# Attention scores and query features as 32-row products in four row tiles, instead of 96 stacked rows

## What was changed

The stacked tiles `q_st` and `k_st` and their copies are gone. `hi` and `lo` exist once per layer. A score is three products over 32 rows, for four heads at a time: head i of the four has rows 32i to 32i+31, so the four go to the four row tiles of the array and to four banks. Query features do the same for two heads. Where maxima are needed, a fourth product with one row adds them, from a tile of its own that is filled by 8 DMAs; where they are not, TensorE doesn't wait for that row. The two slots of a step now wait for one and the same exponential.

```diff
-            def score(it, n):
-                u, kt, s = n // SLOTS, n % SLOTS // 2, n % 2
-                half, g = divmod(u, HG)
-                if n >= BANKS:
-                    pe.wait_ge(exp_done, it * NS + n - BANKS + 1)
-                if half == 0 and n % SLOTS == 0:
-                    for j in (2 * g, 2 * g + 1):
-                        pe.wait_ge(stacked[0][j], it * TILE_DMAS + TILE_DMAS)
-                for i in range(2):
-                    h = G * g + 2 * s + i
-                    mm = pe.matmul(ps[:, 2 * (n % BANKS) + i, :], k_st[0:STACK + 1, h, kt * P:kt * P + P],
-                                   q_st[0:STACK + 1, h, half * HALF:half * HALF + HALF], start=True, stop=True)
-                mm.then_inc(score_mm, 1)
+            def scores(it, m, with_max):
+                u, kt = divmod(m, TT)
                 half, g = divmod(u, HG)
+                keys, queries = slice(kt * P, kt * P + P), slice(half * HALF, half * HALF + HALF)
+                if m:
+                    pe.wait_ge(exp_done, it * NS + 2 * m - 1)
+
+                def bank(i):
+                    return ps[:, 2 * ((2 * m + i // 2) % BANKS) + i % 2, :]
+
+                if with_max:
+                    for i in range(G):
+                        pe.matmul(bank(i), ones_r[D * i:D * i + 1, :], max_rows[D * i:D * i + 1, g, queries],
+                                  start=True, stop=False)
+                for part, (k, q) in enumerate(((hi0, hi0), (lo0, hi0), (hi0, lo0))):
+                    for i in range(G):
+                        rows = slice(D * i, D * i + D)
+                        mm = pe.matmul(bank(i), k[rows, 2 * g, keys], q[rows, 2 * g + 1, queries],
+                                       start=part == 0 and not with_max, stop=part == 2)
+                        if part == 2 and i % 2:
+                            mm.then_inc(score_mm, 1)
...
+            def attention(it, with_max):
+                pe.wait_ge(v_done[0], it * 4 + 4)
+                scores(it, 0, with_max)
+                pe.wait_ge(gate_done, it + 1)
+                scores(it, 1, with_max)
+                for m in range(NS // 2):
+                    if m + 2 < NS // 2:
+                        scores(it, m + 2, with_max)
+                    values(it, 2 * m)
...
                 with pe.If(skip == 0):
                     pe.wait_ge(v_done[0], it * 4 + 4)
                     row_maxima(it)
+                    pe.wait_ge(max_row, it * 16 * H + 16 * H)
+                    attention(it, True)
                 with pe.Else():
                     pe.sem_inc(max_mm, H * TT)
                     pe.sem_inc(max_t_mm, 1)
-                pe.wait_ge(max_row, it * 16 + 16)
...
+                    attention(it, False)
...
-                for j in (2, 3):
-                    pe.wait_ge(stacked[1][j], it * TILE_DMAS + TILE_DMAS)
...
                 def query_features(n):
                     u, j = divmod(n, G)
                     half, g = divmod(u, HG)
                     if n >= 2:
-                        pe.wait_ge(qf_done, it * 2 * H + n - 1)
-                    pe.matmul(ps[:, n % 2, :], pst_q[:, :], q_st[0:STACK, G * g + j, half * HALF:half * HALF + HALF],
-                              start=True, stop=True).then_inc(qf_mm, 1)
+                        pe.wait_ge(qf_done, it * 2 * H + n)
+                    for part, (f, q) in enumerate(((pj_hi, hi1), (pj_lo, hi1), (pj_hi, lo1))):
+                        for i in range(2):
+                            rows = slice(D * (j + i), D * (j + i) + D)
+                            mm = pe.matmul(ps[:, i, :], f[rows, :], q[rows, HG + g, half * HALF:half * HALF + HALF],
+                                           start=part == 0, stop=part == 2)
+                            if part == 2:
+                                mm.then_inc(qf_mm, 1)
```

More of the change, by code:

```diff
@@ L43 @@
 GROUP = 8
-STACK = 3 * D
 EPS = 1e-5
@@ L61 @@
 SUMS = 2 * len(DVE_SUMS)
-TILE_DMAS = 3 * G * 16
 STORES = 3 * 16
@@ L136, in images @@
         bpv_sb = sb("bpv_sb", [P, KC])
-        pst_q = sb("pst_q", [STACK, NF], F32R)
+        pj_hi = sb("pj_hi", [P, NF], F32R)
+        pj_lo = sb("pj_lo", [P, NF], F32R)
         pk_hi = sb("pk_hi", [P, G * NF], F32R)
@@ L143, in images @@
         xn_hi = sb("xn_hi", [P, KC, T], F32R)
[L144 to L147, removed]
+        hi0 = sb("hi0", [P, 2 * HG, T], F32R)
+        lo0 = sb("lo0", [P, 2 * HG, T], F32R)
+        hi1 = sb("hi1", [P, 2 * HG, T], F32R)
+        lo1 = sb("lo1", [P, 2 * HG, T], F32R)
+        ones_r = sb("ones_r", [P, P], F32R)
+        max_rows = sb("max_rows", [P, HG, T], F32R)
+        neg_mx = sb("neg_mx", [H * TT, P], F32R)
         v_sb = sb("v_sb", [P, TT, C])
@@ L163, in images @@
         pj = t_tok[:, 0, 0:NF]
-        pj_hi, pj_lo = (t_tok[:, i, 0:NF].bitcast(F32R) for i in (1, 2))
         ln_tok = t_sb[:].rearrange("p k n -> p (k n)").rearrange("p (t c) -> p t c", t=TT)
@@ L168, in images @@
         mx = rec[:, 0:P]
-        neg_mx = probs[0:H * TT, 1, HALF:HALF + P].bitcast(F32R)
         ctx_sb = h_sb[:, 0, 0:HALF].rearrange("p (j n) -> p j n", n=NF)
@@ L190, in images @@
         xn_rounded = sem("xn_rounded")
-        ones_row = sem("ones_row")
+        ones_ready = sem("ones_ready")
         tiny_ready = sem("tiny_ready")
@@ L213, in images @@
         v_done = [sem("v0_done"), sem("v1_done")]
-        stacked = [[sem(f"stacked{la}{j}") for j in range(2 * HG)] for la in range(2)]
         sq_done = sem("sq_done")
@@ L251, in images @@
         qf_mm = sem("qf_mm")
-        q_stack_free = sem("q_stack_free")
         qf_done = sem("qf_done")
@@ L285, in _ @@
             pool.dma_start(x_sb, x_rows[0]).then_inc(x_in, 16)
-            pool.memset(k_st[STACK:STACK + 1, :, :].bitcast(F32), 1.0).then_inc(ones_row, 1)
+            pool.memset(ones_r[:].bitcast(F32), 1.0).then_inc(ones_ready, 1)
             def for_residual(it):
@@ L299, in row_of_maxima @@
                 pool.sem_inc(x_turn, 1)
-                pool.dma_start(q_st[STACK:STACK + 1, :, :].rearrange("o h (q n) -> o (h q) n", n=P).bitcast(F32),
-                               neg_mx.bitcast(F32)).then_inc(max_row, 16)
+                for g in range(HG):
+                    for i in range(G):
+                        h = G * g + i
+                        pool.dma_start(max_rows[D * i:D * i + 1, g, :].rearrange("o (q n) -> o q n", n=P).bitcast(F32),
+                                       neg_mx[h * TT:h * TT + TT, :].bitcast(F32)).then_inc(max_row, 16)
             with pool.Fori(0, B - 1) as it:
@@ L321, in _, with back @@
                 sp.dma_start(dst, src).then_inc(weights_in, 16)
[L322 to L339, removed]
-                for j in (2, 3):
[L341 to L348, removed]
+            def back(it):
                 sp.wait_ge(t3_done, it * 4 + 4)
@@ L355, in back @@
                 sp.dma_start(gates[:, bass.ds(it * TT * E, TT * E)], g_sb[:]).then_inc(stored, 16)
-            over_images(sp, front, back)
+            with sp.Fori(0, B) as it:
+                back(it)
             sp.wait_ge(stored, (B + 1) * STORES)
@@ L363, in _ @@
             pe.wait_ge(consts_in, 5 * 16)
+            pe.wait_ge(ones_ready, 1)
             products = [[(a, b, kc) for a, b in ((w_hi, xn_hi), (w_lo, xn_hi), (w_hi, xn_lo)) for kc in range(KC)]
@@ L449, in row_maxima @@
                     h, qt = divmod(n, TT)
-                    if n % (G * TT) == 0:
-                        for j in range(n // (G * TT) * 2, n // (G * TT) * 2 + 2):
-                            pe.wait_ge(stacked[0][j], it * TILE_DMAS + TILE_DMAS)
+                    g, rows = h // G, slice(D * (h % G), D * (h % G) + D)
                     if n >= 2:
@@ L455, in row_maxima @@
                     for half in range(2):
-                        mm = pe.matmul(ps[:, 2 * (n % 2) + half, :], q_st[0:STACK, h, qt * P:qt * P + P],
-                                       k_st[0:STACK, h, half * HALF:half * HALF + HALF], start=True, stop=True)
+                        for i, (q, k) in enumerate(((hi0, hi0), (lo0, hi0), (hi0, lo0))):
+                            mm = pe.matmul(ps[:, 2 * (n % 2) + half, :], q[rows, 2 * g + 1, qt * P:qt * P + P],
+                                           k[rows, 2 * g, half * HALF:half * HALF + HALF], start=i == 0, stop=i == 2)
                     mm.then_inc(max_mm, 1)
@@ L533, in norm_to_channels @@
                     mm.then_inc(ln_t_mm[0], 1)
+            def attention(it, with_max):
[7 more added lines that the diff above has]
+                    values(it, 2 * m)
+                    if m == NS // 2 - TT + 3:
+                        pe.wait_ge(h_done, it * UNITS + 3)
+                        project_heads(0, 0, 7)
+                    if m == NS // 2 - TT + 5:
+                        pe.wait_ge(t_done, it * 4 + 1)
+                        project_heads(0, 1, 7)
             def back(it, ahead):
@@ L602, in key_features @@
                     for g in range(HG):
```

(32 more changed lines are left out.)

## What the kernel has to compute

```python
# layer 0, after a group norm
q, k, v = jnp.split(qkv, 3, axis=1)                    # 8 heads, 32 channels each
weight = jnp.einsum('bct,bcs->bts', q * scale, k * scale)
weight = jax.nn.softmax(weight, axis=-1)
h = jnp.einsum('bts,bcs->bct', weight, v)
# layer 1, after a layer norm
q_prime = jnp.exp(jnp.einsum('bhnd,fd->bhnf', q, proj))   # proj: 128 features x 32
k_prime = jnp.exp(jnp.einsum('bhnd,fd->bhnf', k, proj))
context = jnp.einsum('bhmf,bhmd->bhfd', k_prime, v)
out = jnp.einsum('bhnf,bhfd->bhnd', q_prime, context) * D_inv[..., None]
```

## Where the time went without the edit

| what | value |
|---|---|
| median of 3 runs | 1824.89 us |
| span of the profiled execution | 1818.9 us |
| TensorE products (PE) busy | 1486.1 us, 82% |
| TensorE weight loads (PEld) busy | 861.9 us, 47% |
| VectorE (DVE) busy | 1118.1 us, 61% |
| ScalarE (ACT) busy | 930.5 us, 51% |
| scores, line 473 | 1024 products, 326.5 us busy |
| exponentials of the scores, line 783 | 512, 490.6 us busy, mean 1034 ns |
| values, line 507 | 2048 products, 277.5 us busy |
| the DMA queue of SyncE and the other hardware ones (q1) | 52624 packets, 106.88 MB |

### Profiler output for the unedited kernel

How to read it: one execution, slowest core, us unless ns; L and a number is a source line. 1 busy time by engine, 2 the same in 40 slices (tenths; PEclk the granted TensorE clock), 3 DMA queues, 4 the chain that set the end, 5 groups by cost and what they waited for, 6 DMA issues and landing times. The chain is left out here.

```text
span 1818.9 us, 26737 instructions
## 1 busy us (share of the span) xinstructions
PE 1486.1 (82%) x9140; PEld 861.9 (47%) x9140; DVE 1118.1 (61%) x1897; ACT 930.5 (51%) x1234; POOL 60.0 (3%) x61
## 2 busy tenths in 40 slices
PE   4898979897999799998989798979999999611144
PEld 3336643565347533663366535653476337411124
DVE  4677638754775567664866477547765774477622
ACT  3674558464855476465736474648545854300001
POOL 1000000000000000000000000000000000000240
PEclk9899989998999899998999899989999999855556
DMA  5403440046003700352024500460037103110329
GB/s 138 105 1 78 107 122 1 24 108 174 1 24 85 173 25 2 93 124 89 1 56 110 140 1 24 105 177 1 24 70 169 43 1 70 47 62 0 115 39 365
DMA packets 62271, 140.80 MB, mean 77 GB/s; under 512 B 12816, under 2 KB 33040, under 8 KB 62096
## 3 DMA queue, kind: packets, MB, share of 16 engines
q1 hardware_dynamic: 52624, 106.88, 23.8%
q0 software_dynamic: 9472, 31.72, 5.4%
HBM read 35.80 MB, written 27.00 MB: 35 GB/s over the span
## 5 line engine op out<-in xcount | busy, mean ns | idle before, releaser
L783 ACT ACTIVATE probs<-ps 128x1024 f32<-128x1024 f32 x512 | 490.6, 1034 | 181.7 <-PE ps L473 178.2
L473 PE MATMUL ps<-q_st,k_st 97*128 97x512 f32 x1024 | 326.5, 444 | 51.1 <-issue 44.3
L473 PEld LDWEIGHTS ps<-q_st,k_st 97*128 97x128 f32 x1024 | 182.9, 198 | 282.7 <-ACT probs L783 179.5
L1121 DVE TENSOR_TENSOR dacc<-dacc,probs 128x1024 f32<-128x1024 f32 x256 | 296.5, 1217 | 5.0 <-ACT probs L783 5.0
L507 PE MATMUL ps<-probs,v_sb 128*32 128x512 f32 x2048 | 277.5, 613 | 0.0
L1090 DVE RECIPROCAL rec<-ps 128x512 f32<-128x512 f32 x32 | 107.5, 3358 | 154.3 <-PE ps L487 154.3
L1436 ACT ACTIVATE t_out<-rps 128x512 f32<-128x512 f32 x16 | 8.9, 595 | 221.4 <-PE rps L1424 200.5
L1118 DVE TENSOR_TENSOR dacc<-probs 128x1024 f32<-128x1024 f32 x64 | 73.8, 1195 | 77.0 <-ACT probs L783 77.0
L507 PEld LDWEIGHTS ps<-probs,v_sb 128*32 128x32 f32 x2048 | 48.0, 109 | 109.9 <-issue 79.6
L834 ACT ACTIVATE probs<-ps 128x1024 f32<-128x1024 f32 x64 | 65.6, 1025 | 59.0 <-PE ps L604 59.0
L373 PE MATMUL ps<-xn_hi,w_hi 128*128 128x512 f32 x256 | 83.5, 408 | 8.9 <-DVE xn_lo L1033 8.3
(11 more groups left out here) (208 smaller groups left out, 2181.1 us busy)
## 6 DMA issues: line engine op xcount, KB each, us to landing
q_st<-hi SPq DMA_DIRECT2D x256, 128.0 KB, 2.4
k_st<-hi SPq DMA_DIRECT2D x128, 128.0 KB, 2.4
q_st<-lo SPq DMA_DIRECT2D x128, 128.0 KB, 2.4
probs<-in_x POOLq DMA_DIRECT2D x8, 1024.0 KB, 5.1
k_st<-lo SPq DMA_DIRECT2D x64, 128.0 KB, 2.4
t_sb<-in_x POOLq DMA_DIRECT2D x8, 1024.0 KB, 5.9
t_rows<-t_tok SPq DMA_DIRECT2D x8, 1024.0 KB, 5.8
ln_rows<-t_sb SPq DMA_DIRECT2D x8, 1024.0 KB, 7.1
```

Of the source, the lines that this page charges most:

```text
L473: mm = pe.matmul(ps[:, 2 * (n % BANKS) + i, :], k_st[0:STACK + 1, h, kt * P:kt * P + P], q_st[0:STACK + 1, h, half * HALF:half * HALF + HA ...
L783: act.activation(probs[:, n % RING, :], two_banks(2 * (n % BANKS)), ACT.Exp, scale=QK_SCALE).then_inc(exp_done, 1)
L1121: ins = dve.tensor_tensor(acc, acc, probs[:, n % RING, :], ALU.add)
```

## A guess before measuring

The prediction took the attention loop through nearly level TensorE and ScalarE as the bound, with the gain between images: 1825 + 10 (attention) - 63 (idle time) + 24 (query features) = 1796 us, range 1735 to 1865.

## Timing with the edit

Slower: a run takes 4.6% more time than it did.

The changed kernel takes 1906.5 us, the median of 4 runs (1905.18 to 1908.49), against 1825.61 us for the one before on the same chip: a ratio of 1.046, 95% interval 1.0433 to 1.0487. It is slower by 81 us. The profiled execution has a span of 1906.7 us.

What follows compares the result with a forecast made beforehand.

Steps and rivals of the forecast that it cites:

- Row tiles run side by side at the pace of one product: Attention scores: a round of four row tiles takes 0.25 to 0.30 us, three rounds 0.75 to 0.9 instead of 1.1.
- The loop of an undisturbed step becomes 2.2 us: Attention step: exponential 1.03, rounds until their last result, and some 0.2 of handing over make 2.2 us instead of 2.13.
- The forecast's reading of ScalarE: Attention stage before the change: ScalarE writes nine exponentials in 8.49 us, so two in about 1.95 us.
- grows by about 0.3 us, +10 us in all: Attention: longer loop, though steps with column sums get shorter; about +0.3 us per unit, 32 units, +10 us.
- The idle time between images goes, -63 us: Before an image's first scores: TensorE's wait for copies and maxima (mean 6.4 us) goes; with clock loss, 63 us less.
- the slow start that was to go with the idle time: Start of an image: TensorE begins at a lower clock after idling; about 1.5 us of loss, counted as gain.
- Query features cost 24 us more: Query features, where TensorE sets the pace: a pair goes from about 0.6 to 1.0 us; +0.45 x 8 x 7 = +24 us.
- The named way to the other side: Scores: rounds of about 0.40 us through weight loads sharing a path; loop over 2.5 us, time 1875 us; slower overall 0.23.

## Review

### Why the prediction was wrong

The forecast was 1796 us, a gain of 29; measured were 1906.5 us, a loss of 81. The main cause of the loss is the new order of waits in the attention, not the form of the products. Scores for four heads at once make both slots of a step (a slot is two heads for 128 keys) wait for the exponential that the second slot needs, and ask for every pair of slots one slot further ahead of the values. With that order alone, on the kernel before with its 96 stacked rows, the time rose by 75 us to 1896.28 us. The forecast missed by 110 us, and two of its terms have nearly equal parts in that: the attention, 67 us longer where 10 were forecast, and the idle time between images, which was forecast to go (-63) and stayed.

- **Row tiles run side by side at the pace of one product: right.** A step is four heads for 128 keys, a round one product in each of the four row tiles. Three rounds hold TensorE 0.90 us per step, the third starting 0.23 us behind the second; four products of 97 rows held it 1.13. The Trainium skill, TensorE: Matmul & The Clock Gate, section Measured speedup vs the span model, gives 3.07 times for four row tiles of 32 rows and 512 columns. This trace shows more: twelve products in 0.90 us against four in 1.13 us are 3.8 times as many in the same time.
- **The loop of an undisturbed step becomes 2.2 us: right.** It is 2.23. ScalarE's exponential of 1.02 us and the rounds now follow each other, and what TensorE saved became idle time, 0.27 us a step. The forecast's reading of ScalarE was a little off: nine exponentials in 8.49 us are 1.89 us for two, not 1.95. The Trainium skill, TensorEngine Tiling (Array Packing), section PSUM Bottleneck, says that the evacuation of PSUM may set the pace once tiling has made the products faster. The trace agrees in part: an exponential takes 1023 ns (1034 before) and did not become faster with the products, but ScalarE idles as well, 0.29 us a step, so it is the loop through both engines that sets the pace.
- **A unit of attention (four heads, half of the queries, eight steps) grows by about 0.3 us, +10 us in all: this is the step that failed.** It counted the steps of a unit one by one and not what ScalarE has in its queue at the border of two units. There the copy of the finished heads stands between the second and third exponential of the new unit and waits for the last values of the old one; the next scores wait for the third exponential. TensorE idles 1.63 us and the border step takes 5.31 us instead of 3.84, where the forecast had no wait. A unit grew by 1.7 us. With the copy moved two exponentials later the border step was 3.6 us, a unit 20.1 us, and the kernel 27 us faster than the changed one, at 1879.45 us.
- **The start of an image was left out of that step.** The first unit takes 24.5 us instead of 21.15. Most of that lies ahead of the first values, which come 7.11 us after the first scores instead of 4.53: TensorE does the scores of a step, then waits 1.11 us for an exponential, twice in a row. The granted clock is at 0.50 from 255.5 to 263.5 us and at 0.55 to 267.5; before, it was at 0.68 from the fourth to the eighth microsecond after the first scores and at 1.00 from there. With stacked rows and the new order alone the first unit took about 24.1 us. How the 3.3 us split between the longer chain and the low clock stays open. All units of attention together: about +8.4 us per image, 67 us, where 10 were forecast.
- **The idle time between images goes, -63 us: this failed too, in its cause.** "Waiting for the copies and the row of maxima" was read from a row that says only "issue". The copies are gone and the idle time is 6.55 us where it was 6.85, and over all images 43.5 us where it was 51 (44.3, and 6.8 in the first image). In the kernel before, the transfers of that image had landed by about 240 us, and the gap ran from 241.2 to 248.06; only in the first image does the gap end with the row of maxima. In the changed kernel the branch on TensorE makes it: without the branch and the path that it jumps over it was 0.66 us, and the kernel took 1872.47 us. Everything outside the attention and the query features gained 8 us and not 63, and the slow start that was to go with the idle time stayed.
- **Query features cost 24 us more: right for the seven images it counted,** where they cost 21 us, at 0.90 us per pair instead of 0.58. The last image, which the forecast put at nothing, added 8 us.
- **The named way to the other side,** slow rounds of 0.40 us by shared weight loads, did not happen: rounds are 0.23 us. The time ended there by another way.

The sum as measured: +67 for the attention, +29 for the query features, -8 for the rest, 88 us between the two profiled executions (81 between the medians). What the row tiles save by themselves is small beside it: with the new order of the scores the kernel takes 1896 us with stacked rows and 1906 with row tiles, the dearer query features among the latter's cost.

### What to carry to other kernels

When products are grouped for more parallel work, look at what the group waits for: a group starts when its last buffer is free and delivers when its last product ends. Each slot of lead that goes must be paid at the places where the other engine's queue holds something slow, here a copy that waits for the end of a unit. Read both engines' orders across the border of two units, not only in its middle. A wait that the profile calls "issue" names no releaser; before counting it as gain, compare when the supposed releaser was done (here about 1 us before the gap began), and look for a branch there. Of the changed kernel's time, moving the copy gave back 27 us, and leaving out the branch with a path that no image takes 34 us. The two were not tried together.

### What the runs showed of the hardware

- A branch on a flag in the program of TensorE cost about 6 us in an image of the loop (6.55 us of idle time with it, 0.66 without), with the code of both paths in the loop. The same flag and branch in the last image's code, behind the loop, left 1.08 us of idle time.
- TensorE's granted clock fell to its lower level once per image behind 1.63 us of idle time with stacked rows and the new order (0.66 over the next 4 us), and in the kernel with row tiles and the same idle time it stayed at 1.00 at the border shown. It stayed at 0.50 for 8 us from the first scores of an image, behind 6.55 us of idle time, with two waits of 1.11 us among the scores; with stacked rows and waits of 0.26 us it stayed there for 8 us as well.
- Four row tiles of 32 rows with weights of 128 columns take 0.23 us from one round to the next in steady order (second to third round of a step), the loads of all four included.
